# Loads of the last stage issued during the last layer, and a base row made by one transpose

**Profile.** One profiled execution on the slowest core, in us unless ns is written; L12 is line 12 of the kernel. 1 busy time (PEld: TensorE's weight loads), 2 busy tenths in 40 slices (PEclk: granted clock), 3 DMA queues, 4 the chain that ended last, 5 costly groups with the idle time before them and its releaser, 6 DMA issues. The chain is left out here.

```text
span 2163.9 us, 31741 instructions
## 1 busy us (share of the span) xinstructions
PE 1882.9 (87%) x9262; PEld 1352.7 (63%) x9297; DVE 1765.0 (82%) x4900; ACT 1558.5 (72%) x3187; POOL 981.9 (45%) x1003
## 2 busy tenths in 40 slices
PE   1279999999969999999799999978888899998874
PEld 0168787778757888888578888844444444444443
DVE  7868898889868999999699999977777777777743
ACT  0045565556547999999689999958888888888874
POOL 0167777777734444444176666502222222222156
PEclk9989999999988999999899999989999999999998
DMA  1187888877865888888566666669999999999993
GB/s 33 48 322 271 283 280 279 289 276 272 287 230 196 273 271 264 267 272 268 191 218 233 230 228 233 208 229 415 416 413 418 417 408 416 407 403 402 411 336 117
DMA packets 213327, 618.42 MB, mean 286 GB/s; under 512 B 31652, under 2 KB 91413, under 8 KB 212772
## 3 DMA queue, kind: packets, MB, share of 16 engines
q1 hardware_dynamic: 166116, 490.78, 60.7%
q0 software_dynamic: 47040, 125.62, 17.5%
HBM read 335.59 MB, written 283.58 MB: 286 GB/s over the span
## 5 line engine op out<-in xcount | busy, mean ns | idle before, releaser
L462 POOL DMA_INDIRECT fresh<-agg_rows,gat_pos x392 | 398.7, 1017 | 389.2 <-issue 251.9
L713 PE MATMUL v_ps<-x_high,w_high 128*128 128x512 f32 x1176 | 483.6, 411 | 2.0 <-DVE x_low L1037 2.0
L1289 PE MATMUL sum_ps<-xb,ident 128*128 128x512 f32 (+1 forms) x784 | 409.9, 604 | 68.0 <-ACT xb L1386 40.4
L715 PE MATMUL v_ps<-x_high,w_low 128*128 128x512 f32 x1176 | 463.3, 394 | 0.0
L714 PE MATMUL v_ps<-x_low,w_high 128*128 128x512 f32 x1176 | 462.7, 393 | 0.0
L1049 DVE TENSOR_TENSOR_SCAN top<-mask,top,v_ps 128x512 f32<-128x512 bf16 x294 | 376.1, 1280 | 78.7 <-PE v_ps L715 69.0
L1386 ACT ACTIVATE xb<-sum_ps,shiftb,rstdb 128x256 f32<-128x256 f32 (+1 forms) x784 | 371.9, 569 | 60.1 <-DVE shiftb L1362 60.1
L1268 POOL DMA_INDIRECT out_dram<-slot,put_src x168 | 165.7, 986 | 540.9 <-ACT slot L1386 260.6
L1289 PEld LDWEIGHTS sum_ps<-xb,ident 128*128 128x128 f32 (+1 forms) x784 | 139.9, 190 | 222.1 <-issue 110.8
L1348 DVE BATCH_NORM_STATS2 bstatsb<-sum_ps 128x6 f32<-128x256 f32 (+1 forms) x784 | 272.2, 416 | 3.8 <-remote 2.6
L1037 DVE TENSOR_TENSOR x_low<-x_full,x_high 128x1024 fp32r<-128x1024 f32 x196 | 238.9, 1219 | 23.8 <-ACT x_high L554 20.4
(11 more groups left out here) (198 smaller groups left out, 2861.7 us busy)
## 6 DMA issues: line engine op xcount, KB each, us to landing
xb<-in_x_dram SPq DMA_DIRECT2D x130, 768.0 KB, 10.3
out_dram<-xb SPq DMA_DIRECT2D x130, 768.0 KB, 10.4
agg_cols<-agg SPq DMA_DIRECT2D x147, 512.0 KB, 3.6
agg_rows<-rows SPq DMA_DIRECT2D x98, 512.0 KB, 5.2
own<-agg_cols SPq DMA_DIRECT2D x98, 512.0 KB, 4.0
own_rows<-own SPq DMA_DIRECT2D x49, 512.0 KB, 6.7
own_f<-agg_cols SPq DMA_DIRECT2D x49, 512.0 KB, 10.0
slot<-own_rows SPq DMA_DIRECT2D x42, 512.0 KB, 10.6
```

The source lines that it names most:

```text
L462: nc.gpsimd.indirect_dma_start(to[:, g % FILLS, j, :], None, from_[:, :], bass.IndirectOffsetOnAxis(ap=places[:, t:t + 1], axis=0)).then_i ...
L713: nc.tensor.matmul(to[:, :], w_high[:, s, k, out_m], x_high[:, b, s, k, :], start=(start and k == 0), stop=False)
L715: ins = nc.tensor.matmul(to[:, :], w_low[:, s, k, out_m], x_high[:, b, s, k, :], start=False, stop=((one and s == 1 or not one and s == 0) ...
L1289: nc.tensor.matmul(to, ident[0:np_, 0:np_], xb[0:np_, n % NX, q:q + 2, :].rearrange("p r d -> p (r d)"), start=True, stop=False)
```

**Starting point.**

| what | value |
|---|---|
| median of 3 runs | 2165.71 us (2164.63 to 2168.05) |
| profiled execution | 2165.64 us, span 2163.9 us |
| busy, share of the span | PE 87%, DVE 82%, ACT 72%, POOL 45% |
| last stage, first to last | 1426.7 us to the end |
| DMA share and rate, 1500 to 2050 us | 1.01 to 1.02, 402 to 417 GB/s |
| xb<-in_x_dram, out_dram<-xb | 130 issues each, 768.0 KB, 10.3 and 10.4 us to landing |
| own_f<-agg_cols, slot<-own_rows | 49 and 42 issues, 512.0 KB, 10.0 and 10.6 us to landing |
| out_dram<-slot,put_src | 168 indirect issues |

**Reference program.**

```python
for l in range(thetas.shape[0]):
    xi = x[src]
    xj = x[dst]
    e = jax.nn.relu((xj - xi) @ thetas[l].T + xi @ phis[l].T)
    agg = jax.ops.segment_max(e, src, num_segments=N)
    agg = jnp.where(agg < -1e+30, 0.0, agg)
    mu = agg.mean(axis=0)
    var = agg.var(axis=0)
    x = jax.nn.relu((agg - mu) * jax.lax.rsqrt(var + BN_EPS) * gammas[l] + betas[l])
...
x = _layernorm(x + _L0_gnn_ref(x, src, dst, ...), axis=-1)
```

**Change tried.** All tensors of the last stage are now allocated together with those of the layers, over the same memory, in another order, so that some of them lie where the last layer uses nothing. During steps 2 to 44 of the last layer SyncE issues seven block loads, the columns of three groups and the rows of six; the loads of the same data in the last stage are skipped. The base row is split into three bf16 parts as six columns (128 x 2 each), and one transpose puts them as three rows into base3, which GpSimd cleared at the start.

```diff
+        FIRST_ROWS = 6
+        first_loads = {}
+        for n in range(NX):
+            first_loads[2 + 3 * n] = ("block", n, None if n < NX - 1 else NX)
+        for c in range(OWNS):
+            first_loads[22 + 4 * c] = ("cols", c, 10 + 4 * c)
+        for s_ in range(FIRST_ROWS):
+            first_loads[24 + 4 * s_] = ("rows", s_, 22 + 4 * s_)
...
+                    def load_first(g):
+                        kind, n, scanned_step = first_loads[g]
+                        if g == min(first_loads):
+
+                            sp.wait_ge(pos_ready, NG)
+                            sp.wait_ge(w_ev, 4 * LAYERS)
+                            for h in (NG - 2, NG - 1):
+                                sp.wait_ge(*row_out_of(layer - 1, h))
+                        if scanned_step is not None:
+                            sp.wait_ge(scanned[layer], 2 * scanned_step + 2)
+                        if kind == "block":
+                            sp.dma_start(buffer_of(n), block_of(x, x_blocks, n)).then_inc(x_in[n % NX], 16)
+                        elif kind == "cols":
+                            sp.wait_ge(*agg_out_of(layer, n))
+                            sp.dma_start(own_f[:, n, :, :].rearrange("p k f -> p (k f)"), agg_cols[layer][n, :, :]).then_inc(own_in[n], 16)
+                        else:
+                            sp.dma_start(rows_of(n).rearrange("p a d -> p (a d)"), own_rows[n, :, :]).then_inc(slot_in[n], 16)
...
+                        if not more and g in first_loads:
+                            load_first(g)
...
-                    for k in range(KD):
-                        ins = nc.vector.tensor_scalar(spread[:, k, :], ones[:], bn_b[:, k:k + 1], None, ALU.mult)
-                    ins.then_inc(spread_ready, 1)
+                link(nc.vector.tensor_scalar(base_left[:, 0, :], bn_b[:], 0.0, None, ALU.max))
+                link(nc.vector.tensor_copy(base_part[:, 0, :], base_left[:, 0, :]))
+                link(nc.vector.tensor_tensor(base_left[:, 1, :], base_left[:, 0, :], base_part[:, 0, :], ALU.subtract))
+                link(nc.vector.tensor_copy(base_part[:, 1, :], base_left[:, 1, :]))
+                link(nc.vector.tensor_tensor(base_part[:, 2, :], base_left[:, 1, :], base_part[:, 1, :], ALU.subtract))
+                nc.vector.tensor_copy(base_cols[:].rearrange("p k s -> p s k"), base_part[:]).then_inc(spread_ready, 1)
...
-                        ins = nc.tensor.matmul(fin_ps[:, 0, k * P:(k + 1) * P], spread[:, k, :], ident[:], start=True, stop=True)
+                    ins = nc.tensor.matmul(fin_ps[0:3, 0, k * P:(k + 1) * P], base_cols[:, k, :], ident[:], start=True, stop=True)
...
                     for r in range(2):
-                        link(nc.vector.tensor_scalar(base_row[:, r, :], fin_ps[:, 0, :], 0.0, None, ALU.max))
-                    link(nc.vector.tensor_copy(base_part[:, 0, :, :], base_row))
-                    link(nc.vector.tensor_tensor(base_left[0], base_row, base_part[:, 0, :, :], ALU.subtract))
-                    link(nc.vector.tensor_copy(base_part[:, 1, :, :], base_left[0]))
-                    link(nc.vector.tensor_tensor(base_left[1], base_left[0], base_part[:, 1, :, :], ALU.subtract))
-                    link(nc.vector.tensor_copy(base_part[:, 2, :, :], base_left[1]))
-                    link(nc.vector.tensor_scalar(base3[:], base_part[:, 0, :, :], ident[:, 0:1], None, ALU.mult))
-                    link(nc.vector.scalar_tensor_tensor(base3[:], base_part[:, 1, :, :], ident[:, 1:2], base3[:], ALU.mult, ALU.add))
-                    nc.vector.scalar_tensor_tensor(base3[:], base_part[:, 2, :, :], ident[:, 2:3], base3[:], ALU.mult, ALU.add).then_inc(base_ready, 1)
+                    ins = nc.vector.tensor_copy(base3[0:3, r, :], fin_ps[0:3, 0, :])
+                ins.then_inc(base_ready, 1)
```

More of the change, by code:

```diff
@@ L121, in gnn_program @@
         bet = sb("bet", [P, KD, LAYERS], f32)
+        base3 = sb("base3", [P, 2, D], bf16)
+        base_part = sb("base_part", [P, 3, KD], bf16)
+        base_left = sb("base_left", [P, 2, KD], f32)
+        base_cols = sb("base_cols", [P, KD, 3], f32)
         layering, sorting = ExitStack(), ExitStack()
         FILLS = 3
[L126 to L134, removed]
         kcol = sb("kcol", [P, 1], f32, layering)
@@ L155, in gnn_program @@
         junk_pos = sb("junk_pos", [P, 2, ROW], f16, layering)
+        w_raw = sb("w_raw", [P, 2, KD, D], f32, layering)
+        w_full = sb("w_full", [P, 2, KD, D], f32, layering)
+        rows = sb("rows", [P, 2, G, D], f32, layering)
+        mask = sb("mask", [P, EP + 1], bf16, layering)
+        fresh = sb("fresh", [P, FILLS, G, D], f32, layering)
+        own = sb("own", [P, FILLS, G, D], f32, layering)
+        w_high = sb("w_high", [P, 2, KD, D], f32r, layering)
+        w_low = sb("w_low", [P, 2, KD, D], f32r, layering)
+        x_high = sb("x_high", [P, 2, 2, KD, GE], f32r, layering)
+        x_low = sb("x_low", [P, 2, 2, KD, GE], f32r, layering)
+        xt_ps = pb("xt_ps", [P, KD, GE], f32, layering)
         words = [sb(f"words{s}", [P, WC], f32, sorting) for s in range(2)]
@@ L187, in gnn_program @@
         pen = sb("pen", [P, 2, GE], f32r, layering)
-        rows = sb("rows", [P, 2, G, D], f32, layering)
         summ = sb("summ", [P, 2, KD, GE], f32, layering)
-        mask = sb("mask", [P, EP + 1], bf16, layering)
         top = sb("top", [P, 2, KD, GE], f32, layering)
@@ L296, in gnn_program @@
             sorted_by.append(sorted_by[-1] + (n in turn_before) + (4 if opens(n) and level < BITS else 2))
+        layering.close()
+        NX = 7
+        SLOTS = 34
+        OWNS = 3
+        PUTS = 8
+        AHEAD = 10
+        last_block = BLOCKS + (1 if REST else 0) - 1
+        shapes = [(P, R)] * BLOCKS + ([(REST // RR, RR)] if REST else [])
+        after_block = [(g + 1) * (last_block - 2) // SLOTS - 1 for g in range(SLOTS)]
+        groups_after = [[g for g in range(SLOTS) if after_block[g] == n] for n in range(last_block + 1)]
@@ new lines, in gnn_program @@
+        loads_after, acts_after = [[[g for g in range(SLOTS) if after_block[g] - ahead == n] for n in range(-ahead, last_block + 1)]
+                                   for ahead in (5, 2)]
+        late_groups = range(SLOTS, NG)
+        xb = sb("xb", [P, NX, R, D], f32, whole)
+        own_f = sb("own_f", [P, OWNS, KD, GE], f32, whole)
+        slot = sb("slot", [P, SLOTS, G, D], f32, whole)
+        work = {}
+        for kind, rows_ in (("b", R), ("f", G)):
+            work[kind] = (sb("bstats" + kind, [P, 2, rows_, 6], f32, whole), sb("aggr" + kind, [P, 2, rows_, 2], f32, whole),
+                          sb("sd" + kind, [P, 2, rows_], f32, whole), sb("rstd" + kind, [P, 2, rows_], f32, whole),
+                          sb("shift" + kind, [P, 2, rows_], f32, whole))
@@ new lines, in gnn_program @@
+        sum_ps = [pb(f"sum_ps{s}", [P, R, D], f32, whole) for s in range(2)]
+        fin_ps = pb("fin_ps", [P, G, D], f32, whole)
+        names = ("spread_ready", "spread_turned", "base_ready", "s_dve", "added_b", "added_f", "aggr_b", "aggr_f", "sd_b", "sd_f",
+                 "norm_b", "norm_f", "y_b", "y_f", "act_ready", "stored")
+        (spread_ready, spread_turned, base_ready, s_dve_f, added_b, added_f, aggr_b, aggr_f, sd_b, sd_f,
+         norm_b, norm_f, y_b, y_f, act_ready, stored) = [whole.enter_context(nc.semaphore(n + "_o")) for n in names]
@@ new lines, in gnn_program @@
+        x_in, out_done = [[whole.enter_context(nc.semaphore(f"{n}{k}")) for k in range(NX)] for n in ("x_in", "out_done")]
+        own_in = [whole.enter_context(nc.semaphore(f"own_in{b}_o")) for b in range(OWNS)]
+        slot_in = [whole.enter_context(nc.semaphore(f"slot_in{b}_o")) for b in range(AHEAD)]
+        put = [whole.enter_context(nc.semaphore(f"put{b}")) for b in range(PUTS)]
+        x_blocks = x[0:BLOCKS * BLOCK_ROWS, :].rearrange("(n p r) d -> n p (r d)", p=P, r=R)
+        out_blocks = out[0:BLOCKS * BLOCK_ROWS, :].rearrange("(n p r) d -> n p (r d)", p=P, r=R)
@@ new lines, in sum_of, with rows_of, block_of @@
+        def sum_of(g):
+            areas = [fin_ps, sum_ps[1 - last_block % 2][:, 0:G, :], sum_ps[last_block % 2][:, 0:G, :]]
+            return areas[(g - SLOTS) % 3 if g >= SLOTS else 0]
+        def rows_of(g):
+            if SLOTS <= g < SLOTS + NX:
+                return xb[:, (last_block + 1 + g - SLOTS) % NX, 0:G, :]
+            return slot[:, g if g < SLOTS else g - SLOTS - NX, :, :]
+        def block_of(rows_, blocks, n):
+            return blocks[n, :, :] if n < BLOCKS else rows_[N - REST:N, :].rearrange("(p r) d -> p (r d)", r=RR)
@@ new lines, in buffer_of @@
+        def buffer_of(n):
+            np_, r_ = shapes[n]
+            return xb[0:np_, n % NX, 0:r_, :].rearrange("p r d -> p (r d)")
+        FIRST_ROWS = 6
[6 more added lines that the diff above has]
+            first_loads[24 + 4 * s_] = ("rows", s_, 22 + 4 * s_)
```

(195 more changed lines are left out.)

232 lines of the change are left out of this document (removed).

**Forecast.** The prediction took full DMA engines to bound the last stage: 10.2 MB removed is 24.6 us, of which a lead of 6.4 MB, 15 us, remains after the slower start. It forecast 2151 us, range 2144 to 2159.

**After the run.** Change in run time: -0.25%.

The changed kernel takes 2160.26 us (median of 10, 2155.91 to 2163.95) against 2165.36 us (10 runs, 2162.36 to 2168.05): ratio 0.9975, 95% interval 0.9967 to 0.9984, or 5.1 us. The profiled execution took 2156.95 us, one of its fastest, with a span of 2155.2 us; so the difference of the two spans, 8.7 us, is more than the change is worth. Where it lies is read from the last operation on bn_b, the end of each layer.

The account below looks back on a forecast made before the run.

Parts of the forecast that it names:

- the last stage ends when its bytes are through, and a byte taken out is worth its time: Last stage, 1460 to about 2050 us: 16 DMA engines full at 408 to 417 GB/s; 10.2 MB removed is 24.6 us.
- The pace of a block: Last stage after its first block: blocks go at the engines' pace, 28 row tiles in 20 us, 4.3 us a block.
- The lead in bytes: Last stage by 1480 us: 14.3 MB moved against 18.1, a lead of 6.4 MB, 15 us, kept to the end.
- The base row: Head of last stage: the base row's chain shrinks by about 4 us; first block done at about 1440, not 1444.3 us.
- The last layer: Last layer: nothing lost to the added loads, some 10 MB over 290 us raising 229 GB/s by 35.

**Why the prediction missed.**

The prediction said 2151 us (2144 to 2159), a gain of 15 us; measured were 2160.26 us and 5.1 us. The direction was right, the size three times too large.

**The main cause.** The hand-offs between its engines take the last stage as long as its bytes do, so taking bytes out of it brings next to nothing, and the gain that is clear of noise is that of the earlier first block. With half of every block's rows left unstored, 51 MB of the stage's 280 MB or 18%, a block took 4.74 us instead of 4.79, and the stage 734.6 us instead of 738.0; by the prediction's rule 51 MB are some 120 us. (One profile each, on two chips; on one and the same chip the two kernels took 2158.79 and 2161.14 us.) The early loads take out 10.2 MB, and alone they gave a ratio of 0.9992 (interval 0.9979 to 1.0004); the short base row alone gave 0.9986 (0.9977 to 0.9996).

**The step that failed: "the last stage ends when its bytes are through, and a byte taken out is worth its time".** It rested on DMA engines that are busy at a share of 1.02 and move 408 to 417 GB/s, with slack in each other engine's mean. The slack is real, but it is the time of hand-offs in a closed loop. ScalarE has 82% of the time in work, and the rest goes while VectorE makes statistics of the next block or the next scale and shift, which ScalarE then waits for. The chain of waits of the changed kernel shows one round of it, four blocks and a group, from one activation of own_f to the next:

```profile
1471.93 1.40 ACT own_f L1427 x2
...
1473.89 2.85 ACT xb L1417 x6
...
1477.37 2.85 ACT xb L1417 x6
...
1480.71 2.01 DVE bstatsb L1379 x6
...
1484.20 2.01 DVE bstatsb L1379 x6
...
1488.03 2.85 ACT xb L1417 x6
1490.88 1.40 ACT own_f L1427 x2
```

It is 18.95 us (1471.93 to 1490.88) of ScalarE and VectorE in turn, with no DMA in it; what a shorter hand-off would bring was not tried. Seven kernels were profiled: the two, each part alone, the layout alone, and the two with halved stores. From block 0 to block 50 all seven took 237.1 to 238.8 us. Behind block 50 the step is not wholly wrong: with whole stores 36 to 63% of the chain of waits are DMAs, and a block takes 4.82 to 4.88 us; with halved ones there is no DMA in the chain, and it takes 4.74. So there the bytes do cost something, 1.7 to 3%, and no more, as the engines' own loop stands right behind them.

**The pace of a block.** The prediction took 4.3 us from 28 row tiles in one window of 20 us. Such a window catches a group or not, and is right to a tile or two; over 130 blocks it is 4.79. Even the prediction's own window of 100 us, with 131 tiles, gives 4.6. A block with its share of a group moves about 1.96 MB (4.79 us at 409 to 411 GB/s). At 4.3 us a block that would be an estimated 456 GB/s, more than the 417 that the DMA engines moved at most, so the engines seemed able to outrun them by far. At the 4.74 us that a block took with halved stores it is 413 GB/s, and they can't.

**The lead in bytes.** Forecast: 6.4 MB ahead by 54 us after the last operation on bn_b, the end of the last layer, and full DMA engines "carry it unchanged to the end". Summing rate times time over the windows from bn_b, the changed kernel had moved 11.3 MB by then, not 14.3, which with the 10.2 MB of early loads is 3.4 MB ahead of the 18.1 MB of before. By 150 us it is 48.9 + 10.2 against 58.2 MB, 0.9 MB or 2.2 us. SyncE may load block n + 5 only when store n is on its way, so bytes are tied to blocks, and the early ones could only be won once. In between the DMA engines ran at 360 to 400 GB/s, since nothing more had been asked of them.

**The base row.** A saving of about 4 us was forecast, as a small term. It is the only one whose gain alone is clear of noise. The first matmul came 8.3 us after bn_b in all four profiles with the long chain, and 3.8 us in the two with the short chain and the early loads; the first block was on ScalarE 3.4 us earlier than in the kernel before. With the short base row alone the kernel took 2163.47 us against 2166.23 (ratio 0.9986, interval 0.9977 to 0.9996). The two parts need one another at the head: with the loads left in the last stage, TensorE waited for the first block and began 1.6 us later than in the changed kernel.

**The last layer.** The forecast that it would lose nothing held. Layers 1 and 2 took 791.9 us with the early loads and 792.5 without, with TensorE busy 170 of 170 us.

**What stays open.** The new order of the tensors alone gave 0.9996, the loads on top of it 0.9992 and the short base row on top of it 0.9986. If the two parts simply add, the whole is 0.9992 x 0.9986 / 0.9996 = 0.9982 of the kernel before, which lies inside its interval, 0.9967 to 0.9984; whether the loads bring more beside the short base row than alone is within the noise. With whole stores the two profiles with early loads took 386.4 and 386.8 us from block 50 to 130, the three without 385.5, 390.3 and 389.1; that the early loads spare the second half some waits for data was not shown.

**The DMA share as a sign.** With 18% of the bytes gone the DMA share still read 0.92 to 0.93, at 332 GB/s, and the stage was 0.5% shorter. In the Trainium skill, "Perfetto Trace Analysis", section "Identifying the Most-Contended Engine", advises against judging DMA by occupancy, since its 16 engines make that misleading; the traces agree.

**What to carry to other kernels.**

Before taking bytes out of a stage because its DMA engines read full, take many out in an experiment whose result may be incomplete, and see whether the stage moves: a share of 1.02 here stood beside a loop of engines that was as slow by itself. Take the pace of a loop from a hundred rounds, not from one window. Where a stage's later loads wait for its stores, as here, a load ahead of the stage puts its bytes ahead once, and that lead shrinks while the DMA engines have less to do: 10.2 MB became 0.9 MB in 150 us. What comes before the first block moves every block up to the fiftieth.

**What the runs showed of the hardware.**

The DMA share fell less than the traffic: with each store 3 KB a partition instead of 6 KB, it went from 1.01 to 0.92 while the rate went from 411 to 332 GB/s, and a load of 768 KB landed after 7.1 us instead of 11.7.

TensorE's return to the full clock after the gap between the stages cost a varying amount. Its granted clock is 0.50 (1.2 GHz) in the gap and 1.00 (2.4 GHz) again between the second and the fourth pair of the stage's 128x512 matmuls, and the first block came at 14.9, 15.0, 16.5 and 16.5 us after bn_b in four profiles with the same base row. In the Trainium skill, "TensorE: Matmul & The Clock Gate", Part 1 calls the warm-up variable from run to run; the traces agree.

Layer 0 ended between 627.5 and 633.4 us in seven profiles, while layers 1 and 2 together stayed within 1.0 us.
